# The candidate gate's sum leaves PSUM by ScalarE and GpSimd in the plain sweeps of an LSTM

### What does this kernel compute?

```python
def step(carry, x_t):
    h_prev, c_prev = carry
    combined = jnp.concatenate((x_t, h_prev), axis=1)
    f_t = jax.nn.sigmoid(combined @ W_f + b_f)
    i_t = jax.nn.sigmoid(combined @ W_i + b_i)
    c_tilde = jnp.tanh(combined @ W_c + b_c)
    c_t = f_t * c_prev + i_t * c_tilde
    o_t = jax.nn.sigmoid(combined @ W_o + b_o)
    h_t = o_t * jnp.tanh(c_t)
    return ((h_t, c_t), h_t)
```

### Which lines change?

In a plain sweep VectorE adds z to three gates instead of four. ScalarE copies the fourth gate's sum from PSUM to the gate buffer, after the sigmoid of the unit before; GpSimd then adds z to it, after that unit's predecessor's hidden product; ScalarE's tanh of the candidate waits for GpSimd, and TensorE waits for the copy before it fills that half of PSUM again. Sweeps 4 and 7 are as before.

```diff
+        def is_plain(n):
+            return 0 <= n < len(SWEEPS) * U and bool(SWEEPS[n // U].parts) and not SWEEPS[n // U].keep
+
+        def plain_upto(n):
+            return sum(is_plain(m) for m in range(n + 1))
...
@@ GpSimd, unit
+                if k == -1:
+                    if is_plain(n):
+                        pool.wait_ge(tilde_taken, plain_upto(n))
+                        nc.gpsimd.tensor_tensor(g[:, 3, :], g[:, 3, :], z4[:, 3, j, a:a + w], ALU.add)\
+                            .then_inc(tilde_ready, 1)
+                    return
...
-            all_sweeps(pool, unit, (0, 1))
+            all_sweeps(pool, unit, (0, 1, -1))
...
@@ TensorE, unit
                 pe.wait_ge(z_added, n + 1 - U)
+                if is_plain(n - 2):
+                    pe.wait_ge(tilde_taken, plain_upto(n - 2))
...
@@ ScalarE
+            def take_tilde(n):
+
+                i = n % U
+                w = span_of(i)[2]
+                if SWEEPS[n // U].to is None and i >= LIVE:
+                    act.wait_ge(hidden_ready, n - LIVE + 1 - KEEP_FIRST * U)
+                else:
+                    act.wait_ge(oper_ready, n - LIVE + 1)
+                act.wait_ge(unit_summed, n + 1 - U)
+                nc.scalar.copy(gate[n % LIVE][:, 3, 0:w], ps[:, 4 * (n % 2) + 3, 0:w]).then_inc(tilde_taken, 1)
...
                     nc.scalar.activation(g[:, 0:3, :], z[:, 0:3, :], ACT.Sigmoid).then_inc(unit_gated, 1)
+                    if is_plain(n + 1):
+                        take_tilde(n + 1)
+                    if is_plain(n):
+                        act.wait_ge(tilde_ready, plain_upto(n))
                     nc.scalar.activation(g[:, 3, :], z[:, 3, :], ACT.Tanh).then_inc(unit_gated, 1)
...
@@ VectorE, unit
-                    nc.vector.tensor_tensor(z if sw.keep else g, z, ps[:, half:half + 4, 0:w], ALU.add)\
-                        .then_inc(z_added, 1)
+                    if sw.keep:
+                        nc.vector.tensor_tensor(z, z, ps[:, half:half + 4, 0:w], ALU.add).then_inc(z_added, 1)
+                    else:
+                        nc.vector.tensor_tensor(g[:, 0:3, :], z[:, 0:3, :], ps[:, half:half + 3, 0:w], ALU.add)\
+                            .then_inc(z_added, 1)
```

More of the change, by code:

```diff
@@ L263, in gnn_lstm_kernel @@
         unit_gated = sem("unit_gated")
+        tilde_taken = sem("tilde_taken")
+        tilde_ready = sem("tilde_ready")
         ig_ready = sem("ig_ready")
@@ L800, in _ @@
             pe.wait_ge(z_added, LAST * U + 2)
+            pe.wait_ge(tilde_taken, plain_upto(len(SWEEPS) * U - 1))
             for t in range(T):
```

### Where does the old version spend its time?

One profiled execution on the slowest core, in us unless ns is written; L12 is line 12 of the kernel. 1 busy time (PEld: TensorE's weight loads), 2 busy tenths in 40 slices (PEclk: granted clock), 3 DMA queues, 4 the chain that ended last, 5 costly groups with the idle time before them and its releaser, 6 DMA issues.

```text
span 1060.6 us, 14915 instructions
## 1 busy us (share of the span) xinstructions
PE 950.7 (90%) x4981; PEld 553.4 (52%) x4981; DVE 622.6 (59%) x1094; ACT 444.2 (42%) x873; POOL 307.4 (29%) x478
## 2 busy tenths in 40 slices
PE   3799899999999999999945999999998889998774
PEld 1445344555444444444733566677775557765443
DVE  5967756300222332222338999943349997568997
ACT  7635342000320001222257666722236664347785
POOL 2422121000220000000036555522225554555552
PEclk9999999999999999999976999999999999999997
DMA  8000010000040000011153000000000000000003
GB/s 262 1 0 1 1 50 2 1 1 1 0 160 1 1 0 30 20 40 40 30 243 145 1 1 2 1 1 1 2 1 1 2 1 1 2 1 2 1 1 98
DMA packets 10709, 30.34 MB, mean 29 GB/s; under 512 B 916, under 2 KB 1104, under 8 KB 10385
## 3 DMA queue, kind: packets, MB, share of 16 engines
q1 hardware_dynamic: 10641, 29.43, 8.0%
HBM read 16.62 MB, written 12.80 MB: 28 GB/s over the span
## 4 chain that ended last, share of the span: by engine, by line
PE 66%; DVE 17%; ACT 7%; issue 4%; POOL 4%; DMA 0%; DVEq 0%; SPq 0%; POOLq 0%; ACTq 0%
PE ps L788 21%; PE ps L768 13%; DVE arena L1235 8%; PE ps L586 7%; PE ps L719 6%; PE ps L700 6%; DVE arena L1248 5%; PE ps L601 3%; PE ps L724 3%; PE ps L707 3%; PE ps L637 3%; ACT arena L968 3%; POOL arena L536 2%; POOL arena L553 2%; ACT arena L969 1%
## 5 line engine op out<-in xcount | busy, mean ns | idle before, releaser
L788 PE MATMUL ps<-arena 128*128 128x312 bf16 (+1 forms) x3072 | 431.1, 297 | 67.5 <-DVE arena L1235 39.0
L788 PEld LDWEIGHTS ps<-arena 128*128 128x128 bf16 x3072 | 290.0, 97 | 208.7 <-DVE arena L1235 74.6
L536 POOL TENSOR_TENSOR arena<-arena 128x313 f32<-128x313 f32 (+1 forms) x160 | 121.3, 758 | 488.8 <-ACT arena L969 488.8
L1235 DVE TENSOR_TENSOR arena<-arena,ps 128x1252 f32<-128x1252 f32 (+1 forms) x144 | 206.6, 1435 | 85.8 <-PE ps L788 85.7
L968 ACT ACTIVATE arena<-arena 128x939 f32<-128x939 f32 (+1 forms) x160 | 157.5, 984 | 191.8 <-DVE arena L1235 191.8
L1248 DVE TENSOR_TENSOR_SCAN arena<-arena 128x313 f32<-128x313 f32 (+1 forms) x160 | 159.2, 995 | 11.5 <-POOL arena L536 11.5
L768 PE MATMUL ps<-arena 128*128 128x512 f32 (+1 forms) x384 | 134.6, 512 | 0.0
L768 PEld LDWEIGHTS ps<-arena 128*128 128x128 f32 x384 | 72.3, 189 | 61.3 <-issue 61.1
L1088 DVE TENSOR_SCALAR arena<-arena 125x500 bf16<-125x500 int16 x208 | 71.7, 345 | 26.4 <-PE ps L637 23.8
L979 ACT ACTIVATE arena<-arena 128x313 f32<-128x313 f32 (+1 forms) x160 | 72.8, 455 | 19.2 <-DVE arena L1248 18.5
L586 PE MATMUL ps<-arena 128*125 128x512 f32 x160 | 72.8, 612 | 1.6 <-ACT arena L875 1.3
(11 more groups left out here) (154 smaller groups left out, 736.9 us busy)
## 6 DMA issues: line engine op xcount, KB each, us to landing
zx_kept<-arena SPq DMA_DIRECT2D x1, 10000.0 KB, 26.1
arena<-in_L_gnn_w SPq DMA_DIRECT2D x4, 1024.0 KB, 12.6
arena<-in_x SPq DMA_DIRECT2D x5, 448.0 KB
out<-arena SPq DMA_DIRECT2D x10, 224.0 KB
arena<-in_L_gnn_fc_w SPq DMA_DIRECT2D x1, 1024.0 KB, 11.4
arena<-in_L_ffn_W_f SPq DMA_DIRECT2D x1, 1024.0 KB, 5.5
arena<-in_L_ffn_W_i SPq DMA_DIRECT2D x1, 1024.0 KB, 8.9
arena<-in_L_ffn_W_o SPq DMA_DIRECT2D x1, 1024.0 KB, 10.8
```

What stands on the lines that cost most here:

```text
L536: nc.gpsimd.tensor_tensor(g[:, 1, :], g[:, 1, :], g[:, 3, :], ALU.mult).then_inc(ig_ready, 1)
L788: mm = nc.tensor.matmul(ps[:, 4 * (n % 2) + q, 0:w], w_part[part][:, k, q, j * P:(j + 1) * P], oper[sw.source][:, k, a:a + w], start=(part ...
L1235: nc.vector.tensor_tensor(z if sw.keep else g, z, ps[:, half:half + 4, 0:w], ALU.add)\
```

### How fast was the old version?

| What | Value |
|---|---|
| Median of three runs | 1063.3 us |
| Profiled execution | 1062.3 us |
| Its span | 1060.6 us |
| TensorE busy (matmul) | 950.7 us, 90% |
| VectorE busy | 622.6 us, 59% |
| ScalarE busy | 444.2 us, 42% |
| GpSimd busy | 307.4 us, 29% |

### What was predicted before the run?

The prediction took a closed loop through ScalarE's tanh and GpSimd's passes to set the pace: 14 us lost in sweeps 1 to 3, 5 and 6 level, some 10 us in 8 and 9, about +24 us, so 1087 us, range 1070 to 1106.

### Did it help?

The kernel takes 1126.24 us (median of 4 runs, 1125.56 to 1126.96) against 1062.8 us for the kernel before beside it: ratio 1.06, interval 1.0582 to 1.0619, slower by 63 us. The forecast was 1087 us, so the direction was right and the size was not. The profiled span grew from 1060.6 to 1123.8 us.

The account below looks back on a forecast made before the run.

Parts of the forecast that it names:

- The closed loop: Plain sweeps, once per unit: tanh, i*g, hidden product, z add, next tanh take about 2.75 us; sweeps 1 to 3 lose 14 us.
- The z add on GpSimd "about 0.70 to 0.74 us": The new third GpSimd pass per unit in plain sweeps, sized by the product beside it at about 0.70 to 0.74 us.
- Sweeps 5 and 6 "about level": In sweeps that subtract a base, the loop of about 2.75 us about equals their 2.72 us per unit.
- GpSimd's sum of 2.2 us: GpSimd's passes per unit of a plain sweep, with the third added, sum to 2.2 us, which would fit.
- Sweeps 8 and 9, some 10 us through ScalarE's copy and squares: There ScalarE's extra copy and squares lengthen the same loop by an estimated 0.2 to 0.45 us x 32, some 10 us.
- VectorE's gain turns into a wait: In plain sweeps VectorE's shorter add gives no gain, as the loop makes it wait; sweeps 1 to 3 lose 0.30 us x 48.
- the rival of 1044 us: ScalarE and GpSimd overlap better, VectorE stays pace-setter, half of 39 us arrives: about 1044 us; faster by over 0.2% had 0.11.
- The gain by width: VectorE's add in plain sweeps loses a quarter of its columns: 0.36 us per unit, 39 us over 112 units.

### Why was the prediction right in direction and wrong in size?

The main cause of the measured outcome is exclusion between GpSimd and VectorE. The new z add reads SBUF on GpSimd just when VectorE runs passes with two SBUF inputs, the scan and the subtraction, and the two hardly overlap: the one that comes second does most of its work after the first has ended. With two fills of the same length that only write in place of the z add, at the same point in the order and with the same waits, the kernel took 1075.7 us instead of 1126.2: 50.5 of the 63.4 us of loss go with the reading (one run, but the difference is ten times the spread between runs of one kernel, 5 us at most). The other 13 us are the loop that was forecast.

- **The closed loop** (tanh, i*g, hidden product, z add, tanh; 2.75 us a unit, 14 us in all in sweeps 1 to 3): right. With the fills the loop measured 2.72 us, and sweeps 1 to 3 lost 4.3 us each, 13 us. With the z add put ahead of the products, which opens the loop, an in-place sweep fell from 51.7 to 42.9 us.
- **The z add on GpSimd "about 0.70 to 0.74 us"**: the step that failed, mis-sized. Undisturbed it does take 0.74 us, but in the in-place sweeps (1 to 3) it took 1.23 to 1.35 us, because a scan was running when it came. The loop became 3.2 to 3.3 us, and sweeps 1 to 3 lost 37 us instead of 14. The sign was in the profile before: a scan took 1.18 us in the in-place sweeps, where a hidden product ran beside it, and 0.84 to 0.88 us in the later sweeps, where it mostly did not. The sum took GpSimd's durations from places where its pass had come first, or had only VectorE's add from PSUM beside it.
- **Sweeps 5 and 6 "about level"**: wrong for the same reason; they lost 6.4 us each. GpSimd's sum of 2.2 us, which "would fit", was weighed alone, without the scan and the subtraction (0.86 and 0.49 us) that it shares time with. There the loop through the tanh is not what costs: with the loop opened they took 51.7 us, and with the fills they were back at 44.2 us. What costs is that GpSimd's three passes, the scan and the subtraction hold each other up; the kernel before with one more GpSimd pass, which read two SBUF inputs and which nobody waited for, went to 51.8 us in these sweeps, and its subtraction from 0.49 to 1.12 us.
- **Sweeps 8 and 9, some 10 us through ScalarE's copy and squares**: the size was near (4.9 and 9.6 us, 14.5 together) by luck, as the reason was wrong. With copy and squares in place and only the z add's reading gone, they took 47.8 and 49.8 us against 47.2 and 49.2 before the change.
- **VectorE's gain turns into a wait**: right. Its add fell from 1.43 to 1.10 us, and with the copy kept and the z add gone the kernel took 1064.9 us, no faster than before the change. So the rival of 1044 us, in which half of the gain arrives, did not come about even without GpSimd's part. By that kernel's timeline the copy delays the tanh by 0.30 us, and VectorE waits for i*g in the in-place sweeps (22 waits, 9.8 us, from 575 to 680 us); that the copy is what uses up the gain is not shown by a run of its own. The gain by width was a little larger than stated, too: 0.36 us x 112 is 40 us, not 39.

The exclusion is what the Trainium skill states in SBUF — State Buffer, section "Who interferes with whom": a VectorE instruction with two SBUF inputs contends with a GpSimd instruction that reads SBUF, not with one that only writes it. The runs here agree on both sides: the z add went from 0.74 to 1.35 us beside a scan, and a fill kept its 0.36 us. The same section says that a VectorE instruction with at most one SBUF input, outside its faster two-port modes, does not contend; the i*g product of the kernel before, which ran wholly inside the PSUM add (617.90 to 618.64 within 617.54 to 618.96), took 0.74 us and agrees.

How the loss in sweeps 1 to 3 splits depends on which cause is taken out first: opening the loop gives back 8.8 of 12.4 us, taking out the reading 8.1, since a stretched pass costs most inside a closed loop. Fills and loop opened together were not tried. With the loop opened an in-place sweep is still 3.5 us above the 39.3 us before the change; one more reading pass that nobody waits for cost the kernel before 3.9 us in such a sweep, which is near it.

### What carries over to other kernels?

Before work goes from VectorE to GpSimd, add up GpSimd's SBUF-reading passes and VectorE's passes with two SBUF inputs as if they were on one engine. The sum is a warning rather than a forecast, as it came out too large here: 0.74 x 3 + 0.49 + 0.86 = 3.6 us by undisturbed durations, against 3.16 us measured per unit in sweeps 5 and 6, and 0.74 x 3 + 0.86 = 3.1 us against 2.7 us in the in-place sweeps with the loop opened (passes overlap a little where one follows the other). Before the change the sum with two GpSimd passes was 2.8 us and the unit 2.76 us in sweeps 5 and 6, but VectorE's own three passes also make 2.8 us there, so that unit bears out neither. An add with one input in PSUM is not in that sum, so taking columns from it to make a GpSimd pass trades time that GpSimd does not hold up for time that it does. A pass that is put behind others in an engine's fixed order closes a loop when what follows waits for it; count the loop, and take its durations from units in which the passes meet the same neighbours as they will after the change.

### What was not expected of the hardware?

A GpSimd pass that nobody waits for costs 25 us over 80 units, by VectorE's longer passes: the scan went from 1.18 to 1.33 us in the in-place sweeps and the subtraction from 0.49 to 1.12 us in sweeps 5 and 6, 27 us together. The one that comes second shows the wait as its own busy time, not as idle time: the scan 1.33 instead of 0.86 us, the subtraction 1.12 instead of 0.49, the z add 1.35 instead of 0.74. So busy shares hide it: VectorE's busy time rose from 622.6 to 634.8 us although its adds in the plain sweeps had lost a quarter of their columns. After the other's end the second still needed 0.53 to 0.67 us of a scan's or product's 0.74 to 0.86 us, and 0.34 of the subtraction's 0.49 us.
